# Other parts for the joint mixture program, and a power as the pause between runs of indirect transfers

**Profiler page.** How to read it: one execution, slowest core, us unless ns; L and a number is a source line. 1 busy time by engine, 2 the same in 40 slices (tenths; PEclk the granted TensorE clock), 3 DMA queues, 4 the chain that set the end, 5 groups by cost and what they waited for, 6 DMA issues and landing times. The chain is left out here.

```text
span 1332.0 us, 28236 instructions
## 1 busy us (share of the span) xinstructions
PE 1013.0 (76%) x6835; PEld 848.9 (64%) x6836; DVE 767.0 (58%) x2839; ACT 558.4 (42%) x1653; POOL 752.2 (56%) x802
## 2 busy tenths in 40 slices
PE   2599988726758699997778586299879875599992
PEld 2499988723347699997778586134344434588882
DVE  4533335358685244665558354479978977465542
ACT  0256656637514466764233133252255131233441
POOL 2657483641036656776767675264726643777654
PEclk9899999958867899998989799599989996799996
DMA  7958788500004466774676486000000000578884
GB/s 232 290 189 260 232 245 251 164 20 0 0 13 172 167 219 232 233 222 157 212 234 215 152 268 194 12 0 0 1 0 0 0 0 15 185 265 269 272 267 136
DMA packets 198792, 199.71 MB, mean 150 GB/s; under 512 B 22212, under 2 KB 140310, under 8 KB 198678
## 3 DMA queue, kind: packets, MB, share of 16 engines
q1 hardware_dynamic: 123138, 136.22, 30.0%
q0 software_dynamic: 16384, 33.59, 8.8%
q10 hardware_dynamic: 59156, 28.57, 7.6%
HBM read 52.44 MB, written 49.02 MB: 76 GB/s over the span
## 5 line engine op out<-in xcount | busy, mean ns | idle before, releaser
L611 PE MATMUL gelu_hb<-gelu_xsT,gelu_weights 128*128 128x128 f32 x2208 | 305.8, 284 | 8.0 <-issue 7.9
L611 PEld LDWEIGHTS gelu_hb<-gelu_xsT,gelu_weights 128*128 128x128 f32 x2208 | 281.1, 200 | 9.4 <-issue 8.5
L708 ACT ACTIVATE gelu_hid<-gelu_hb,gelu_weights 128x128 f32<-128x128 f32 x736 | 209.8, 370 | 125.9 <-PE gelu_hb L611 116.2
L1190 POOL DMA_INDIRECT slots_x<-gelu_xn,gelu_index x176 | 172.7, 981 | 106.1 <-DVE gelu_index L921 55.8
L622 PE MATMUL gelu_ob<-w,gelu_hid 128*128 x1472 | 197.8, 278 | 0.0
L622 PEld LDWEIGHTS gelu_ob<-w,gelu_hid 128*128 128x128 f32 x1472 | 182.7, 195 | 0.2 <-issue 0.2
L961 DVE TENSOR_TENSOR gelu_ys<-gelu_ob,bias 128x128 f32<-128x128 f32 x184 | 51.4, 290 | 210.9 <-PE gelu_ob L622 190.8
L1851 POOL TENSOR_TENSOR rwkv_tw<-rwkv_tw,rwkv_qr 128x512 f32<-128x512 f32 x64 | 79.4, 1273 | 53.4 <-DVE rwkv_tw L1810 44.5
L602 PE MATMUL gelu_turn<-ident,gelu_xs 128*128 128x128 f32 x276 | 58.5, 296 | 64.0 <-DMA gelu_xs<-slots_x 57.1
L611 PE MATMUL swiglu_hb<-swiglu_xsT,swiglu_weights 128*128 128x128 f32 x736 | 99.0, 278 | 0.7 <-issue 0.7
L701 ACT COPY gelu_xsT<-gelu_turn 128x256 f32<-128x256 f32 x138 | 51.7, 375 | 107.1 <-PE gelu_turn L602 105.7
(11 more groups left out here) (375 smaller groups left out, 1996.8 us busy)
## 6 DMA issues: line engine op xcount, KB each, us to landing
gelu_weights<-w SPq DMA_DIRECT2D x184, 258.0 KB
gelu_weights<-s SPq DMA_DIRECT2D x92, 256.0 KB
swiglu_weights<-s SPq DMA_DIRECT2D x92, 256.0 KB
gelu_xs<-slots_x SPq DMA_DIRECT2D x69, 256.0 KB
slots_y<-gelu_ys ACTq DMA_DIRECT2D x138, 128.0 KB
swiglu_xs<-slots_x SPq DMA_DIRECT2D x23, 256.0 KB
slots_y<-swiglu_ys ACTq DMA_DIRECT2D x46, 128.0 KB
slots_x<-zeros SPq DMA_DIRECT2D x2, 1984.0 KB, 12.6
```

Source lines behind the costliest of these rows:

```text
L611: last = pe.matmul(hb[j][:, c * P:(c + 1) * P], weights[:, j, c * P:(c + 1) * P], xsT[j // SET][:, j % SET, :], start=True, stop=True)
L708: last = act.activation(hid[:, j % RING, c * P:(c + 1) * P], hb[j][:, c * P:(c + 1) * P], ACT.Gelu, bias=weights[:, j, FF + c:FF + c + 1])
L1190: pool.indirect_dma_start(slots_x[:, :], bass.IndirectOffsetOnAxis(index[p][:, k, g:g + 1], 0), tokens[p][:, g, :], None).then_inc(sent[p] ...
```

**Timings so far.**

| what | value |
|---|---|
| median of 3 runs | 1338.36 us (1335.45 to 1344.96) |
| the profiled execution's own time | 1333.75 us |
| its span | 1332.0 us |
| TensorE, VectorE, ScalarE, GpSimd busy | 1013.0, 767.0, 558.4, 752.2 us |

**Reference program.**

```
logits = layernorm(x) @ gate            # 8 experts
keep the 2 largest, softmax over them
GELU:   y_e = gelu(xn @ w1[e] + b1[e]) @ w2[e] + b2[e]     # 128 -> 512 -> 128
        x  += 0.5 * layernorm(sum_e p_e * y_e)
SwiGLU: y_e = (silu(xn @ w1[e].T) * (xn @ w3[e].T)) @ w2[e].T  # 128 -> 256 -> 128
        x  += 0.5 * sum_e p_e * y_e
```

**Patch.** The joint program is cut in GELU parts of 4, 8, 12, 8 groups (4, 12, 8, 8 before) and SwiGLU parts of 12, 8, 8, 4 (8, 12, 8, 4 before). Tokens and results of the parts get other buffers, the side work of all engines gets other places, and GpSimd another order. The small operation of `rest` becomes a power in place of an addition, in all three mixture programs. Tiles, iterations and transfers stay the same in number.

```diff
-PARTS_OF = {("gelu",): ((4, 12, 12, 4),), ("swiglu",): ((8, 12, 8, 4),), ("gelu", "swiglu"): ((4, 12, 8, 8), (8, 12, 8, 4))}
+PARTS_OF = {("gelu",): ((4, 12, 12, 4),), ("swiglu",): ((8, 12, 8, 4),), ("gelu", "swiglu"): ((4, 8, 12, 8), (12, 8, 8, 4))}
...
         if both:
-            tokens += [of(apart, 0, behind), of(xn, GROUP0[2], behind + 1),
+            tokens += [of(apart, 0, behind), of(spare[0], 0, behind + 1),
                        of(xn, 0, behind + 2), of(xn, PART_GROUPS[behind + 2], behind + 3)]
         NCOLS = len(kinds) * GROUPS
...
-                [of(apart, PART_GROUPS[behind], 3), of(small, 0, 3)] if both else halves(small, PART_GROUPS[3])]
+                [of(xn, GROUP0[3], 3), of(small, 0, 3)] if both else halves(small, PART_GROUPS[3])]
         if both:
-            back += [halves(xn, PART_GROUPS[behind], GROUP0[2]), beside_xn(behind + 1), halves(apart, PART_GROUPS[behind + 2]),
-                     halves(small, PART_GROUPS[behind + 3])]
+            back += [[of(xn, GROUP0[2], behind), of(apart, 0, behind)], beside_xn(behind + 1),
+                     [of(xn, GROUP0[3], behind + 2), of(xn, 0, behind + 2)], halves(small, PART_GROUPS[behind + 3])]
...
+                                           1: {0: at(copy_tokens, 2, 2)},
                                            6: {0: at(copy_tokens, 3, 0), 1: at(copy_tokens, 3, 1)},
-                                           12: {1: at(scale_lower, 0, 0)},
-                                           15: {0: at(scale_lower, 1, 0)},
-                                           16: {3: at(scale_lower, 1, 1)},
-                                           17: {0: at(copy_tokens, 4, 0), 1: at(copy_tokens, 4, 1)},
-                                           18: {2: at(scale_lower, 1, 2)},
-                                           19: {1: at(scale_lower, 2, 0)},
-                                           21: {1: at(copy_tokens, 5, 0), 2: at(copy_tokens, 5, 1), 3: at(copy_tokens, 5, 2)},
-                                           23: {2: at(scale_lower, 2, 1)},
-                                           28: {3: at(scale_lower, 3, 0)},
-                                           30: {0: at(scale_lower, 3, 1)},
-                                           32: {0: at(copy_tokens, 6, 0), 1: at(copy_tokens, 6, 1)},
-                                           33: {0: at(scale_lower, 4, 0)},
-                                           34: {1: at(copy_tokens, 7, 0), 2: at(scale_lower, 4, 1)},
-                                           40: {1: at(scale_lower, 5, 0)},
-                                           41: {3: at(scale_lower, 5, 1)},
-                                           43: {1: at(scale_lower, 5, 2)}}}[kinds]
+                                           9: {1: at(scale_lower, 0, 0)},
+                                           12: {0: at(scale_lower, 1, 0)},
+                                           13: {0: at(scale_lower, 1, 1)},
+                                           15: {0: at(copy_tokens, 4, 0), 1: at(copy_tokens, 4, 1), 2: at(copy_tokens, 4, 2)},
+                                           23: {0: at(scale_lower, 2, 0)},
+                                           24: {0: at(scale_lower, 2, 1)},
+                                           25: {3: at(copy_tokens, 5, 0)},
+                                           26: {0: at(copy_tokens, 5, 1) + at(scale_lower, 2, 2)},
+                                           27: {0: at(scale_lower, 3, 0)},
+                                           28: {3: at(scale_lower, 3, 1)},
+                                           30: {2: at(copy_tokens, 6, 0), 3: at(copy_tokens, 6, 1)},
+                                           33: {0: at(copy_tokens, 7, 0)},
+                                           35: {0: at(scale_lower, 4, 0)},
+                                           40: {0: at(scale_lower, 4, 1)},
+                                           41: {1: at(scale_lower, 4, 2)},
+                                           42: {2: at(scale_lower, 5, 0)},
+                                           44: {1: at(scale_lower, 5, 1)}}}[kinds]
...
-                rests.step(pool.tensor_tensor(pause[:, :], res["ones"][:, 0:SUB], res["neg_half"][:, 0:SUB], ALU.add))
+                rests.step(pool.tensor_tensor(pause[:, :], res["ones"][:, 0:SUB], res["neg_half"][:, 0:SUB], ALU.pow))
...
             for q in range(QUADS[0]):
                 fetch(0, q)
-            send(3)
+            if both:
+                send(3, range(0, 4))
+            else:
+                send(3)
             gate_power(3)
             if gelu:
                 shift()
+            if both:
+                final_power(0, 0)
             await_sets(-(-TILE0[2] // SET))
             if both:
-                final_power(0, 0)
                 fetch(1, 0)
-                fetch(1, 1, choices=[0])
+                fetch(1, 1)
                 final_power(1, 0)
-                fetch(1, 1, choices=[1])
+                send(3, range(4, 6))
+                final_power(1, 1)
+                send(3, range(6, 8))
                 power(4)
-                fetch(1, 2, choices=[0])
-                final_power(1, 1)
-                fetch(1, 2, choices=[1])
                 for p in range(PARTS):
                     pool.wait_ge(sent[p], SENT[p])
+                send(4)
+                gate_power(4)
                 await_sets(-(-TILE0[3] // SET))
                 fetch(2, 0)
-                send(4, range(0, 4))
-                final_power(1, 2)
+                fetch(2, 1)
                 final_power(2, 0)
-                send(4, range(4, 6))
+                fetch(2, 2, choices=[0])
+                final_power(2, 1)
+                fetch(2, 2, choices=[1])
                 power(5)
-                send(4, range(6, 8))
-                gate_power(4)
-                fetch(2, 1)
-                send(5, range(0, 4))
-                final_power(2, 1)
-                send(5, range(4, 12))
-                gate_power(5)
                 await_sets(TILE0[4] // SET)
                 fetch(3, 0)
+                final_power(2, 2)
                 fetch(3, 1)
+                send(5, range(0, 2))
                 final_power(3, 0)
+                send(5, range(2, 4))
+                power(6)
+                send(5, range(4, 8))
                 final_power(3, 1)
-                power(6)
+                gate_power(5)
+                power(7)
+                pool.wait_ge(combined, QUAD0[3])
                 for p in (4, 5):
                     pool.wait_ge(sent[p], SENT[p])
                 await_sets(-(-TILE0[5] // SET))
                 fetch(4, 0)
-                power(7)
-                fetch(4, 1)
                 send(6)
                 gate_power(6)
                 send(7)
                 gate_power(7)
+                fetch(4, 1)
+                fetch(4, 2)
                 await_sets(-(-TILE0[6] // SET))
                 for q in range(QUADS[5]):
                     fetch(5, q)
```

More of the change, by code:

```diff
@@ L675, in _ @@
                       ("gelu", "swiglu"): {0: {2: at(turn_tokens, 2, 0), 3: at(turn_tokens, 2, 1)},
-                                           1: {2: at(logits, 2, 0) + at(logits, 2, 1)},
+                                           1: {0: at(turn_tokens, 2, 2), 2: at(logits, 2, 0) + at(logits, 2, 1) + at(logits, 2, 2)},
                                            2: {2: at(count_tokens, 2)},
@@ L679, in _ @@
                                            7: {2: at(count_tokens, 3)},
[L680 to L687, removed]
+                                           15: {0: at(turn_tokens, 4, 0), 1: at(turn_tokens, 4, 1), 2: at(turn_tokens, 4, 2),
+                                                3: at(logits, 4, 0) + at(logits, 4, 1) + at(logits, 4, 2)},
+                                           16: {3: at(count_tokens, 4)},
+                                           25: {3: at(turn_tokens, 5, 0)},
+                                           26: {0: at(turn_tokens, 5, 1), 1: at(logits, 5, 0) + at(logits, 5, 1)},
+                                           27: {1: at(count_tokens, 5)},
+                                           30: {2: at(turn_tokens, 6, 0), 3: at(turn_tokens, 6, 1)},
+                                           31: {0: at(logits, 6, 0) + at(logits, 6, 1), 3: at(count_tokens, 6)},
+                                           33: {0: at(turn_tokens, 7, 0), 1: at(logits, 7, 0)},
+                                           34: {0: at(count_tokens, 7)}}}[kinds]
             run(pe, body, beside,
@@ L1093, in _ @@
                                            8: {0: at(places, 3), 2: at(table, 3)},
-                                           9: {0: at(gates, 1)},
+                                           9: {0: at(gates, 1), 3: at(combine, 0, 0) + at(norm, 0, 0)},
+                                           10: {1: at(finish, 0, 0)},
                                            11: {0: at(gates, 2)},
```

(31 more changed lines are left out.)

**After the run.** The edit cost 2.9% of the run time.

The changed kernel took 1378.02 us (median of 10 runs, 1373.43 to 1382.01), beside 1338.45 us for the kernel before: 39.6 us more, ratio 1.0294 with the 95% interval 1.0273 to 1.0314. Its profiled execution took 1378.44 us, with a span of 1376.7 us where it was 1332.0.

A forecast was written before the change was run, and what follows sets the result against it. GpSimd's indirect transfers were taken to bound the joint program, TensorE waiting for tokens in slots_x. Sum: 1338 + 3 (part 6) + 3 (tail) + 4 (GELU program) = 1348 us; predicted 1347 us, range 1316 to 1370.

The forecast's parts named there:

- 0.83 us times 81 pauses, 67 us of GpSimd: All three mixture programs: the power lengthens every pause; about 35 us fall in the joint program, the rest in the others.
- What of it reaches the end: Joint program: of about 35 us more pauses, part 6 ends 3 us behind and the tail grows about 3 us.
- less the 10 won and the idle time they fill: Before part 5 is sent: about 20 us of transfers and 25 us of powers, reduced by these two.
- a delay of 25 us at part 5: Joint program: part 5 ends at about 690 instead of 665 us, leaving TensorE some 10 us behind there.
- 3 + 3 us: Joint program: 3 us behind at part 6, and about 3 us of tail from fetches put off, with their powers.
- The new parts, taken by themselves: Joint program: part 1 gains about 10 us by eight transfers fewer; 168 transfers against 152 before part 5 cost about 20.
- Part 5 ends at about 690 instead of 665 us: Joint program: part 5's later end in the profile's time; its first tile is needed two iterations (13 us) later.
- near 750, 3 us behind: Joint program: part 6, with eight fetches fewer before it, ends near 750 us where it ended at 747.
- some 4 us, by the longer part 1: GELU program before the joint one: the longer part 1 delays TensorE by some 4 us.
- The last mixture program: Program after the joint one: shares the rest of the 67 us of pauses, but has no term in the sum.
- The strongest other side: Joint program: the 44 us of waits halve if powers fall in idle time, about 1318 us; faster by over 1%: 0.28.
- 106 us of idle time: GpSimd's idle time before sends alone, taken as room in which most of the powers could fall.

**Why the prediction was wrong on the size.**

The main cause of the 39.6 us is the power in the pause between runs of indirect transfers. With the power as the only edit the kernel before went from 1335.7 to 1368.7 us (+33.0); with the new parts, buffers and order and the old addition it went from 1335.7 to 1339.8 us (+4.1, within its interval of no change). An addition stretched to 0.86 us, in place of the power's 1.04 us, cost 24.0 us, in the same proportion: 0.46 us of kernel time for each microsecond added to GpSimd's list. That it is the length alone is not quite shown, as VectorE was busy 28.5 us more beside that long addition.

The prediction said slower, 1347 us within 1316 to 1370; 1378.0 was measured. Its steps:

- "0.83 us times 81 pauses, 67 us of GpSimd": right. The trace of the changed kernel has 67.5 us more in the pauses.
- What of it reaches the end: this is the step that failed. The prediction counted the idle time of GpSimd as room ("less the 10 won and the idle time they fill"), let a delay of 25 us at part 5 shrink to 3 at part 6, and kept 3 + 3 us for the joint program. With the power alone the sends of part 5 ended 14.8 us later and those of part 7 24.4, so that nothing of it was made good; that program got 24.2 us longer, with the whole change 30.1. Its 44 pauses are 36.5 us more, and GpSimd's idle time gave only 13.2 us of them back. The idle time was no free room, because it hangs in part on GpSimd itself. One stretch was followed back: in the changed kernel its longest idle stretch, 27.75 us ahead of part 4's send, is the wait for a route that starts from a power that GpSimd had to work off its list first. With the short pause the same stretch was 28.14 us; the start moved, the gap did not. With the order of before, GpSimd's waits for VectorE gave 4.8 of 53.2 us, and its waits for stores to slots_y 8.4 of 17.3.
- The new parts, taken by themselves: right in direction, off in size. With the short pause part 1 was sent 13 us earlier (10 predicted); part 5 ended 24 us later, where the prediction has the fetches put ahead of it (20) less those 10. That subtraction counts the 10 twice: part 2 has four groups more, so the eight transfers taken from part 1 are back by its end (2.4 us earlier there), and the 168 transfers against 152 already hold both. Sixteen transfers and 4 us of powers make the 24. At the end of part 7's send all but 0.9 us was made good, as 32 transfers follow there where 56 stood, with 11 us more of idle time between them. On the whole the new parts cost 4 us or nothing.
- "Part 5 ends at about 690 instead of 665 us": with the whole change it ended at 718. Counted from the joint program's first send that is 43 us later, 24 by the parts and the rest by the power and its four more pauses up to there.
- Part 6 "near 750, 3 us behind": with the whole change its sends ended at 781 us. The end of part 7's send, next in the list, was 26 us later, counted from the joint program's first send, of which 25 are the power's.
- The first mixture program, "some 4 us, by the longer part 1": the size was right for the power alone, by luck, as the place was wrong. With the power alone it was 4.3 us, and with the power between fetches only still 3.4 us. Four pauses stand in the last fetches of that program, 4 x 0.83 = 3.3 us, where little is left to hide them; that these are the cost was not tested by itself. In the profiled execution of the whole change that program took 8.6 us more although it is the same code; the other 4 us were not traced to anything and did not come back in the run with the power alone.
- The last mixture program was given nothing. The traces show 6.2 us more with the power alone and 5.4 with the whole change, against the one profile of before; the kernel with the new parts and the short pause, in which this program is unchanged, also took 2.2 us more there, and the kernel without any pause 2.9, so some 3 to 6 us are the pause's.
- The strongest other side, about 1318 us "if most powers fall in GpSimd's idle time", rests on the same error and was not seen. Its 106 us of idle time were misread as well: 41.6 of them are the issue between two transfers, which no pause can fill, and they are those of all GELU sends, not of the joint program alone. Even with no pause at all the kernel gained 5.7 us.

**What to carry to other kernels.**

An engine that is idle for a sixth of a stretch (70.5 of 447.6 us here) can still be the one that bounds it, if what it waits for was started by an earlier entry of its own ordered list. Then the gap moves along and takes little up. To price a longer entry, follow one idle stretch back to what released it; only a gap whose end is set by something that does not depend on the engine is room. With the power as the only edit the waits for stores gave half of their time, the waits for VectorE a tenth. Count transfers up to the same point of the list in both orders, once: a part made smaller is paid back by the part made larger behind it. And a small operation repeated 81 times between others is priced by the time from one run's start to the next one's, not by its own length: it was +0.88 us for the power and only -0.25 us for taking the addition away, since a wait of 0.28 us took the place of 0.30 us of issue.

**What the runs showed of the hardware.**

A power on GpSimd is paid by the column: 128x4, 128x8 and 128x12 took 1046, 1654 and 2286 ns in the kernel before, some 155 ns for each further column. An addition took 210 ns for 128x4 and 859 ns for 128x400, 1.6 ns for each further column with both inputs from one small tile, and the 128x512 addition to x 1.27 us, 2.1 ns for each further column. The Trainium skill (GPSIMD Engine Reference, section 3.1) gives 4497 ns for an addition of 2048 columns, by estimate 2.2 ns each. The addition to x agrees roughly; the 128x400 one, and those of 128x512 in the RWKV layer that took 1.09 us (1.7 ns), were faster.

Long additions on GpSimd went with a slower VectorE: with 81 of 0.86 us beside it VectorE's own busy time went from 767.0 to 795.5 us for the same instructions, and the scaling of fetched GELU results into xn from 345 to 488 ns in the mean. The middle one of these 28 stayed at 346 ns, but the longest took 1747, so single instructions were held up. Powers of 1.04 us in the same places left it at 769.2 us. A gap of some 0.30 us stood before an indirect transfer whether another transfer or a pause preceded it (0.28 behind a pause), and taking all pauses away left the transfers at some 0.96 us each: in these runs they were not needed for speed.
